# Attention scores from float32r pieces, two heads in the two row halves of the array

## What was changed

Queries and keys are cut into two float32r pieces that add up to the float32 value, and three products (high-high, high-low, low-high) are kept, so a head has 48 rows, and 50 with the two pieces of the maximum. Two heads lie side by side at rows 0 and 64, each with its own PSUM bank; a bank now holds one head with both halves of its queries or keys. Maxima masks of self and cross are all added by VectorE unless they are primed. A mask matmul becomes two of 64 rows per bank, for which swapped copies of the identity and of the masks are kept. The third copy step of each split goes; ORDER is the old one without these steps.

```diff
-QUERY_PIECES = [0, 0, 0, 1, 1, 2]
-KEY_PIECES = [0, 1, 2, 0, 1, 0]
+PIECES = 2
+QUERY_PIECES = [0, 0, 1]
+KEY_PIECES = [0, 1, 0]
 ROWS = HD * len(QUERY_PIECES)
-MAX_ROWS = ROWS + 3
+MAX_ROWS = ROWS + PIECES
+PARTS = 2
+PART = P // PARTS
...
 def added(key):
     b, l, step = key
-    row = ADDED.get((l, step[:3]))
-    return row is not None and row.split()[b][int(step[3:])] == "1" and not primes(b, l, step)
+    if step[:3] != "max" or primes(b, l, step):
+        return False
+    return l in ("self", "cross") or l == "l2" and ADDED_L2.split()[b][int(step[3:])] == "1"
...
-        query_stack = each("query_stack", [P, H, S], BF16, n=QUERY_STACKS)
-        key_stack = each("key_stack", [P, H, S], BF16, n=KEY_STACKS)
+        query_stack = each("query_stack", [P, H // PARTS, S], FP32R, n=QUERY_STACKS)
+        key_stack = each("key_stack", [P, H // PARTS, S], FP32R, n=KEY_STACKS)
...
-                    a_.copy(bank[:, :, 0:n], twice(masked[:, t, 0:n], n)).then_inc(primed, 1)
+                    a_.copy(bank[:, :, 0:n], masked[:, :, 0:n]).then_inc(primed, 1)
...
-                        a_.copy(mask_for_exp(b, l)[:], bank[:]).then_inc(taken, 1)
+                        a_.copy(mask_for_exp(b, l)[:], bank[:])
+                        for i in range(PARTS):
+                            last = a_.copy(swapped_for_exp(b, l)[part(i, PART)], bank[part(1 - i, PART)])
+                        last.then_inc(taken, 1)
...
-                v.drain()
-                part = (slice(0, HD), slice(0, 1)) if of_keys and l == "l2" else (slice(0, P), slice(0, C))
-                v.tensor_copy(pieces[part[0], 1, part[1], :], rest[part[0], part[1], :]).then_inc(done, 1)
-                v.drain()
-                v.tensor_tensor(pieces[part[0], 2, part[1], :], rest[part[0], part[1], :],
-                                pieces[part[0], 1, part[1], :], ALU.subtract).then_inc(done, 1)
+                last.then_inc(done, 1)
...
+            def mask_unit(unit, masked, turned_over, n):
+                for identity, mask in ((ident_b, masked), (ident_swapped, turned_over)):
+                    for i in range(PARTS):
+                        pe.matmul(unit[i][0][:, :, 0:n], identity[part(i, PART), :], mask[part(i, PART), :, 0:n],
+                                  start=mask is masked, stop=False, skip_group_check=True)
...
-                    bank, filled = unit_to_fill(pe, key, t)
-                    if masked is not None:
-                        pe.matmul(bank[:, :, 0:n], ident_b[:], twice(masked[:, t, 0:n], n), start=True, stop=False,
-                                  skip_group_check=True)
-                    for i in range(2):
-                        h = 2 * u + i
-                        last = pe.matmul(bank[:, i, 0:n], queries[0:ROWS, h, t * P:(t + 1) * P],
-                                         keys[0:ROWS, 0 if l == "l2" else h, columns(l, t)],
-                                         start=fresh and i == 0, stop=i == 1, skip_group_check=True)
-                    last.then_inc(filled, 1)
+                    for i, (bank, filled) in enumerate(unit):
+                        last = pe.matmul(bank[:, t, 0:n], queries[part(i, ROWS), u, t * P:(t + 1) * P],
+                                         keys[part(i, ROWS), 0 if l == "l2" else u, columns(l, t)],
+                                         start=fresh and t == 0, stop=t == 1, skip_group_check=True)
+                        if t == 1:
+                            last.then_inc(filled, 1)
...
-                    if l == "l2":
-                        last = pe.matmul(bank[:, :, 0:n], keys[0:MAX_ROWS, 0, k * P:(k + 1) * P],
-                                         queries[0:MAX_ROWS, 2 * u:2 * u + 2, columns(l, k)],
-                                         start=fresh, stop=True, skip_group_check=True)
-                    for i in range(2 if l != "l2" else 0):
-                        h = 2 * u + i
-                        last = pe.matmul(bank[:, i, 0:n], keys[0:MAX_ROWS, h, k * P:(k + 1) * P],
-                                         queries[0:MAX_ROWS, h, columns(l, k)],
-                                         start=l not in HAS_MASK and i == 0, stop=i == 1, skip_group_check=True)
-                    last.then_inc(filled, 1)
+                    for i, (bank, filled) in enumerate(unit):
+                        last = pe.matmul(bank[:, k, 0:n], keys[part(i, MAX_ROWS), 0 if l == "l2" else u, k * P:(k + 1) * P],
+                                         queries[part(i, MAX_ROWS), u, columns(l, k)],
+                                         start=fresh and k == 0, stop=k == 1, skip_group_check=True)
+                        if k == 1:
+                            last.then_inc(filled, 1)
```

More of the change, by code:

```diff
@@ L7 @@
 BF16 = mybir.dt.bfloat16
+FP32R = mybir.dt.float32r
 I32 = mybir.dt.int32
@@ L401, in is_out, with is_split @@
     return use in OUT_NO.place
+def is_split(use):
+    return not is_unit(use) and use[2] in ("q", "keys")
 def head_in(slot):
@@ L463, in build @@
         values_l2 = each("values_l2", [P, T, HD + 1])
-        key_l2 = each("key_l2", [P, 1, S], BF16)
+        key_l2 = each("key_l2", [P, 1, S], FP32R)
         summed = each("summed", [P, T, E])
@@ L544, in build @@
         band_ready = sem("band_ready")
+        swapped = sem("swapped")
         def attention_before(numbers, key, n):
@@ L582, in emptyings @@
             bank, n = HOMES[use]
-            return sum(not is_out(u) and not is_unit(u) for u in USERS[bank][:n + 1])
+            return sum(not is_out(u) and not is_unit(u) and not is_split(u) for u in USERS[bank][:n + 1])
         def wait_free(eng, use):
@@ L649, in mask_for_max, with swapped_for_exp, turned_maxima, part @@
         def mask_for_max(b, l):
-            return neg_band if l == "l2" else neg[l][b % MASKS]
+            return neg_band if l == "l2" else neg[NEG_NO.place[b, "self", "inputs" if l == "self" else "negc"] % NEGS]
         def mask_for_exp(b, l):
             return neg_band if l == "l2" else neg_turned[MASKT_NO.place[b, l, "maskt"] % MASKS]
-        def twice(ap, n):
-            return ap.unsqueeze(1).broadcast_to((P, 2, n))
+        def swapped_for_exp(b, l):
+            return neg_band_swapped if l == "l2" else neg_turned_swapped[MASKT_NO.place[b, l, "maskt"] % MASKS]
+        def turned_maxima(n):
+            return max_rows[Q * (n % 2):Q * (n % 2) + PIECES * HC, :]
+        def part(i, rows):
+            return slice(PART * i, PART * i + rows)
         def wait_features(eng, b, l):
@@ L704, in copies @@
                 cut = (b, l, "ksplit" if keys else "qsplit")
+                if keys and l != "l2" and KEY_NO.place[cut] < KEY_STACKS:
+                    sp.wait_ge(stack_ones[KEY_NO.place[cut]], 1)
+                elif keys and l == "l2" and b < SLOTS:
+                    sp.wait_ge(zeroed, 1)
                 if keys and l == "l2":
@@ L897, in run @@
                                            + ("turn" + PIECES_NO.earlier(key, HALVES)[2][-1],))
-                        piece = [max_pieces[:, n % HALVES, :, HC * k:HC * (k + 1)] for k in range(3)]
-                        g.tensor_copy(piece[0], neg_max[:, half])
+                        high, low = [max_pieces[:, n % HALVES, :, :, k, :] for k in range(PIECES)]
+                        g.tensor_copy(high, neg_max[:, half])
                         g.drain()
-                        g.tensor_tensor(max_rest[:], neg_max[:, half], piece[0], ALU.subtract)
-                        g.drain()
-                        g.tensor_copy(piece[1], max_rest[:])
-                        g.drain()
-                        g.tensor_tensor(piece[2], max_rest[:], piece[1], ALU.subtract).then_inc(max_cut, 1)
+                        g.tensor_tensor(low, neg_max[:, half], high, ALU.subtract).then_inc(max_cut, 1)
                         g.drain()
@@ L962, in prime @@
                 n = width(l)
-                for t in range(T):
-                    bank = wait_free(act, (key, t))
-                    home, use_no = HOMES[key, t]
+                for i in range(PARTS):
+                    bank = wait_free(act, (key, i))
+                    home, use_no = HOMES[key, i]
                     if use_no == 0:
                         act.wait_ge(banks_open, home)
-                    a_.copy(bank[:, :, 0:n], twice(masked[:, t, 0:n], n)).then_inc(primed, 1)
+                    a_.copy(bank[:, :, 0:n], masked[:, :, 0:n]).then_inc(primed, 1)
             def run(keys):
@@ L980, in run @@
                             act.wait_ge(weighed, WEIGH_NO.upto(before[:2] + (f"weigh{int(before[2][3:]) // 2}",)))
-                        for k in range(T):
-                            bank = wait_full_unit(act, key, k)
-                            a_.activation(probs[:, n % PROB_BUFS, k, :, 0:width(l)], bank[:, :, 0:width(l)], ACT.Exp,
+                        for i in range(PARTS):
+                            bank = wait_full_unit(act, key, i)
```

(81 more changed lines are left out.)

245 lines of the change are left out of this document (113 added, 132 removed), and 12 rows, old and new, of the table CHAIN.

## The program it belongs to

```python
B, S, E, H, HD = 16, 256, 256, 16, 16        # FF = 1024
# self, cross: per-head weights shared by all heads, mask from the inputs
energy = einsum('nqhd,nkhd->nhqk', q, k)
energy = where(mask == 0, -1e20, energy)
attn   = softmax(energy / sqrt(E))
out    = einsum('nhqk,nkhd->nqhd', attn, v) @ Wo.T + bo
# cross is followed by layer norm and relu FFN; l1 and l3 attend to ctx without a mask;
# l2 has one key and value head and a window of 128 keys around each query, then a gate
# and an rms norm; l3 is followed by a gelu FFN. All in float32.
```

## The kernel as it stood

| what | value |
| --- | --- |
| median of three runs | 2327.18 us |
| span of the profiled execution | 2318.7 us |
| TensorE matmul busy | 2209.6 us, 95% |
| TensorE weight load busy | 1647.6 us, 71% |
| VectorE busy | 1681.8 us, 73% |
| ScalarE busy | 1287.7 us, 56% |
| GpSimd busy | 519.6 us, 22% |
| mean granted TensorE clock | 0.980 |
| chain that ended last | TensorE 68%, issue 17%, VectorE 4%, GpSimd 3% |

### Its profile

One profiled execution on the slowest core, in us unless ns is written; L12 is line 12 of the kernel. 1 busy time (PEld: TensorE's weight loads), 2 busy tenths in 40 slices (PEclk: granted clock), 3 DMA queues, 4 the chain that ended last, 5 costly groups with the idle time before them and its releaser, 6 DMA issues.

```text
span 2318.7 us, 49813 instructions
## 1 busy us (share of the span) xinstructions
PE 2209.6 (95%) x17619; PEld 1647.6 (71%) x17619; DVE 1681.8 (73%) x4243; ACT 1287.7 (56%) x2685; POOL 519.6 (22%) x1120
## 2 busy tenths in 40 slices
PE   7999999999999999999999999999999999999967
PEld 4667777767776676776767677777777677776744
DVE  6767688877768778577875868677767878686442
ACT  4554556575464656646464665555575654655522
POOL 4221122331212132221222222111332211221110
PEclk7999999999999999999999999999999999999987
DMA  7322132232212133212122332112223221222100
GB/s 237 99 73 72 45 84 72 72 93 55 74 47 58 40 107 91 59 48 79 39 61 56 108 89 71 51 48 60 77 68 86 77 58 46 54 60 56 47 16 9
DMA packets 164246, 159.15 MB, mean 69 GB/s; under 512 B 17825, under 2 KB 162721, under 8 KB 162977
## 3 DMA queue, kind: packets, MB, share of 16 engines
q1 hardware_dynamic: 164000, 155.97, 24.6%
HBM read 35.71 MB, written 4.19 MB: 17 GB/s over the span
## 4 chain that ended last, share of the span: by engine, by line
PE 68%; issue 17%; DVE 4%; POOL 3%; ACT 2%; POOLq 2%; DMA 2%; SPq 1%; DVEq 1%; ACTq 0%
PE bank L1349 16%; PE bank L1339 12%; PE bank L1379 8%; PE bank L1447 8%; PE bank L1410 7%; PE bank L1402 4%; PE bank L1330 3%; PE bank L1568 2%; PE bank L1375 2%; PE bank L1405 1%; DVE neg_max L1217 1%; POOL rstd L823 1%; POOL resid L833 1%; DMA key_stack<-key_pieces 1%; PE bank L1450 1%
## 5 line engine op out<-in xcount | busy, mean ns | idle before, releaser
L983 ACT ACTIVATE probs<-bank 128x512 f32<-128x512 f32 (+1 forms) x1280 | 645.2, 586 | 239.8 <-PE bank L1410 196.6
L1217 DVE TENSOR_REDUCE neg_max<-bank 128x2 f32<-128x512 f32 (+1 forms) x994 | 599.6, 660 | 93.3 <-PE bank L1379 90.0
L1349 PE MATMUL bank<-par,hidden_t 128*128 128x256 f32 x1792 | 416.6, 382 | 8.3 <-ACT hidden_t L917 5.4
L1349 PEld LDWEIGHTS bank<-par,hidden_t 128*128 128x128 f32 x1792 | 332.7, 190 | 60.3 <-ACT hidden_t L917 9.2
L1410 PE MATMUL bank<-query_stack,key_stack 99*128 99x256 bf16 x2048 | 339.9, 275 | 4.7 <-ACT bank L968 2.5
L1339 PE MATMUL bank<-tok_t,par 128*128 128x256 f32 x1408 | 334.8, 387 | 2.7 <-ACT tok_t L917 2.4
L1379 PE MATMUL bank<-key_stack,query_stack 96*128 96x256 bf16 x2048 | 316.1, 276 | 19.5 <-issue 13.3
L1339 PEld LDWEIGHTS bank<-tok_t,par 128*128 128x128 f32 x1408 | 262.6, 193 | 40.4 <-ACT tok_t L917 4.8
L1410 PEld LDWEIGHTS bank<-query_stack,key_stack 99*128 99x128 bf16 x2048 | 195.0, 99 | 114.7 <-issue 16.1
L1379 PEld LDWEIGHTS bank<-key_stack,query_stack 96*128 96x128 bf16 x2048 | 194.7, 99 | 100.1 <-issue 31.4
L1447 PE MATMUL bank<-probs,values 128*17 128x256 f32 x4096 | 258.2, 384 | 1.6 <-ACT probs L983 1.2
(11 more groups left out here) (176 smaller groups left out, 3352.4 us busy)
## 6 DMA issues: line engine op xcount, KB each, us to landing
query_stack<-query_pieces SPq DMA_DIRECT2D x480, 128.0 KB, 2.4
key_stack<-key_pieces SPq DMA_DIRECT2D x384, 128.0 KB, 2.5
tok_t<-in_x_features SPq DMA_DIRECT2D x16, 256.0 KB, 2.8
m_in<-in_mask_self SPq DMA_DIRECT2D x16, 256.0 KB, 3.2
x_in<-in_x SPq DMA_DIRECT2D x16, 256.0 KB, 3.2
c_in<-in_ctx SPq DMA_DIRECT2D x16, 256.0 KB, 2.9
ctx_t<-in_ctx_features SPq DMA_DIRECT2D x16, 256.0 KB, 3.0
m_in<-in_mask_cross SPq DMA_DIRECT2D x16, 256.0 KB, 3.1
```

Source lines behind the costliest of these rows:

```text
L983: a_.activation(probs[:, n % PROB_BUFS, k, :, 0:width(l)], bank[:, :, 0:width(l)], ACT.Exp, scale=SCALE[l]).then_inc(exped, 1)
L1217: v.tensor_reduce(neg_max[:, n % HALVES, t, 2 * (u % 4):2 * (u % 4) + 2], bank[:, :, 0:width(l)], AX.X, ALU.max, negate=True).then_inc(max ...
L1349: last = pe.matmul(bank[:, t, :], src[:, t * P:(t + 1) * P], weight, start=(t == 0 and n == 0), stop=(n == len(parts) - 1), skip_group_che ...
```

## Forecast, written ahead of the run

TensorE, busy 95% of the span, was taken to bound the kernel. Score pairs (164 us) and maxima masks (45 us) gave 209 us off TensorE, 60% of it off the end: 2327 - 125, about 2200 us, range 2080 to 2400.

## Measured

The kernel now needs 4.8% more time.

The changed kernel takes 2434.48 us (2429.96 to 2439.6) against 2322.78 us before (now the median of four runs): a ratio of 1.0477, with a 95% interval of 1.0443 to 1.0511. It is 112 us slower; the forecast was 2200 us, range 2080 to 2400. The profiled execution took 2435.93 us and has a span of 2434.1 us.

What follows compares the result with a forecast made beforehand.

Steps and rivals of the forecast that it cites:

- the added masks: Maxima on VectorE: two additions and two accumulator reads replace one reduction per bank, 0.51 us more, about 105 us in all.
- the 0.14 us itself: Score matmuls on TensorE: a half-height pair takes 0.14 us instead of 0.22, about 164 us less over 2048 pairs.
- TensorE bounds this kernel ... So I count TensorE time: Whole kernel: TensorE, busy 95% of the span with the chain of waits through it, sets the time.
- the 60% of the saving: End time: of 209 us off TensorE, 60% comes off, since the order was laid out for old durations: 125 us.
- The way to slower that was named: Score pairs' float32r weight loads don't overlap: 0.28 us a pair against 0.22, about 2410 us; slower by over 1% had 0.27.
- the 209 us of the forecast: TensorE time removed: about 164 us from score pairs and some 45 us from maxima masks of the first two layers.

## Afterwards

### Why the prediction was wrong

**What held.** The forecast took two half-height float32r score matmuls to stream side by side and to cost 0.14 us a pair, where two bf16 ones cost 0.22. They do stream side by side, and where pair follows pair in a longer run they cost 0.118 us. That VectorE could carry the added masks held too: moved alone into the kernel before, they cost 14 us at the end (2338.5 us), and when the changed kernel got its masks back on TensorE it took 2433.2 us, the same as with them on VectorE. Their price was oversized: 105 us came from adding record lengths that overlap, and VectorE's busy time rose by 30 us.

**The first step that failed** is the 0.14 us itself, put on all 2048 pairs, with 0.03 us for what the weight loads add and nothing for the change between whole and half height. The scores come in units of two pairs, and 493 of the 644 stretches of them hold one unit or two before other matmuls follow. Between float32 matmuls a lone unmasked unit lengthened TensorE's stream by 0.63 us, 0.31 a pair, where the bf16 unit took 0.44; two units in a row took 0.87 us after 0.88. The lost time stands at the first pair (0.09 us), between the first pair and the second (0.10), and at the two matmuls behind the unit (0.09 and 0.10). The counts of matmuls and the best distances promised 285 us less streaming (2064 to 1779 us). In place, with each matmul given the time until the next one starts, score and mask matmuls took 66 us less and everything else on TensorE 182 us more.

**The second step that failed** is "TensorE bounds this kernel ... So I count TensorE time", and with it the 60% of the saving that was to come off the end. The busy share of 95% was read as use. A matmul's record lasts 0.38 us where the next one may start after 0.22, so short waits vanish under the records. Streaming came to 2064 of 2319 us, and even that was not what the time hung on. With the mask matmuls of the exponentials taken out of the kernel before, 130 us of streaming, it took 2301.2 us, 23 us less: 18%. With the same masks taken out of the changed kernel, 127 us, it took 2454.4 us, 20 us more, at a lower granted clock (0.919 and not 0.953).

The Trainium skill, page "Perfetto Trace Analysis", opening note on judging how close a kernel is to roofline, calls matmul busy time a bad metric, because matmuls are pipelined. The trace agrees: before, TensorE was busy for 95% of the span and streamed for an estimated 89% (2064 of 2319 us).

**The main cause.** The halves saved little in this order of steps, and what the change brings with them costs time: banks filled and awaited in pairs, float32r operands, masks on VectorE. Built up step by step from the kernel before, with the lone unit's share of TensorE's stream read from each trace (steps from the unrounded medians):

| kernel | median us | step | lone unit, us |
| --- | --- | --- | --- |
| before | 2324 | | 0.44 |
| maxima masks on VectorE | 2338 | +14 | 0.44 |
| and two banks awaited and filled together, one joint wait ahead of the values | 2377 | +38 | 0.44 |
| and the rest of the change, at full height, operands read as bf16 | 2410 | +34 | 0.45 |
| and float32r operands, whose loads of 128 weights take 193 ns and not 98 | 2449 | +38 | 0.47 |
| and two heads in the two halves: the changed kernel | 2434 | -14 | 0.63 |

The last line is the heart of the change. By the count of pairs it takes some 250 us of streaming away, and it earns 14 us, while it brings 1288 changes between whole and half height, some 980 of them where nothing was lost before. Half height alone, put into the bf16 kernel with nothing to gain from it but some overlap, took 2408.1 us, 84 us more than before, and a lone unit 0.74 us there. These 84 us and the steps of the table need not add, and the 34 us of the third step were not taken apart. That the pairing costs its 38 us by waits among the engines fits the traces: TensorE waits for ScalarE ahead of the product with the values for 1.2 us in the kernel before, 5.3 with the pairing and 19.5 in the changed kernel, and in the windowed layer for 2.4, 5.7 and 10.6 us.

The Trainium skill bears on the float32r step: page "TensorE: Matmul & The Clock Gate", section "Weight-path perf modes — Fast Weight Load (FWL) and DoubleRow", says that the fast load is used for 128 weights whose type is not FP32. The trace agrees: 193 ns with float32r operands, which the profile lists as f32, and 98 ns with a bf16 view of the same buffers.

**The way to slower that was named** had 2410 us, 24 us from the measured time: the two weight loads of a pair were to follow each other, a pair at 0.28 us. The two loads overlap, they start some 3 ns apart. The 0.14 us of one load were busy time divided by records, and those records start 0.11 us apart. A pair of a lone unit did cost 0.31 us, but by the changes of height and a late second pair, while in longer runs a pair cost 0.118; and most of the steps that made the time longer are not in that story. That its number comes near is luck.

**The range** (2080 to 2400) ended 34 us too low. Its upper end rested on that one rival; several small delays at once, with almost no gain against them, had no place in it.

**What stays open** is whether another order of the steps, with longer runs of pairs, would bring the 285 us out. All runs kept the order; none tried another one, so that the order is to blame is argued and not shown. What is shown is that in this order 18% of 130 us of streaming came off the end when it was taken out of the kernel before. Why the second pair comes late is open as well: it does not with bf16 at half height (0.11 us after the first), nor does a lone float32r unit at full height lose that time (0.47 us for its four matmuls).

### What to carry to other kernels

Before counting a faster matmul, take a known amount of streaming out of the old kernel and see what comes off the end: here 130 us gave 23, and at that rate the 209 us of the forecast were worth 38 and not 125. Half-height pairs pay in long runs; where they alternate with full-height work every few matmuls, price each stay at half height at 0.3 us (0.74 and 0.44 us with bf16) and ask how many there are. Take the price of a matmul from where it will stand, between its neighbours, and not from the best distance in a stream. When one engine's work is cut in a kernel whose engines wait for each other in turn, look first at what the change does to latency (joint waits, slower loads, buffers freed later).

### What the runs showed of the hardware that was not expected

- A change between whole-height and half-height matmuls makes the next one start 0.09 to 0.1 us late: 0.31 us from a float32 matmul of 256 columns to a half-height one, with bf16 and with float32r, against 0.22 us to a full-height one. On the way back the same is lost, and the second float32 matmul is late as well (0.32 us after the first, against 0.22).
- At half height the second float32r pair of a run starts 0.22 us after the first, the third and fourth 0.12 us after the one ahead; with bf16 at half height the second matmul follows in 0.11.
- A float32r load of 128 weights takes about 0.19 us whether it fills 48 rows or 128 (195 and 193 ns), against 98 to 99 ns for bf16. In a long run of float32r matmuls of 256 columns it is hidden (0.12 us from one to the next at full height).
- The granted clock was lower in every run with half-height matmuls: 0.953 after, 0.961 with the maxima masks back on TensorE, 0.958 with half height alone, 0.919 with 127 us of masks taken out; in the profiled runs at full height it was 0.973 to 0.980. Waits alone do not explain it: the span less TensorE's busy time was 103 us with half height alone and 192 us at full height with the bf16 view, at 0.977. Of the two levels, 1.2 and 2.4 GHz, the lower one held for 2 x (1 - 0.953) x 2434 = 229 us after and some 397 us with the masks taken out, against 93 us before. Between float32 matmuls of 256 columns alone that added 12 us before, 26 after and 40 with the masks taken out; what it cost in all was not measured.
